# Score stacks filled by six DMAs from paired tiles in place of nine

## The diff under test

The high and the low part of Q lie side by side in one tile `QX` of 1024 columns (high in the first 512), those of K in `KX`. One DMA writes the high part of Q to the first two bands of `Qs`, one the low part to the third. For each head of a pair one DMA writes high and low K on alternating partitions of the first two bands and one writes high K into the third. `Ks` is laid out by head first (two runs of 512 columns), so a score matmul reads its two heads' 256 columns at a distance of 512 columns instead of side by side. The bytes written to the stacks are the same, rows of K are 2 KB in place of 1 KB. Four more waits in VectorE's list stand behind waits for the same values that were already passed.

```diff
+        QX, KX = ({x: sb(f"{n}{x}", [128, 1024]) for x in (1, 3)} for n in ("QX", "KX"))
+        QH, KH = ({x: t[x][:, 0:512] for x in (1, 3)} for t in (QX, KX))
+        QU, KU = ({x: t[x][:, 512:1024] for x in (1, 3)} for t in (QX, KX))
...
-            return 144 * (D // 4 + 1)
+            return 96 * (D // 4 + 1)
...
-                        for c, src in enumerate((QH[x], QU[x], QH[x])):
-                            S.op.dma_start(Qb[32 * c:32 * c + 32, :], src[r, :]).then_inc(d_st[J % 2], 16)
-                        for c, src in enumerate((KH[x], KH[x], KU[x])):
-                            for h in range(2):
-                                p, s = 32 * c + 16 * h, 32 * j + 16 * h
-                                S.op.dma_start(q3(Kb)[p:p + 16, :, 256 * h:256 * h + 256],
-                                               q3(src[:, :])[s:s + 16, :, :]).then_inc(d_st[J % 2], 16)
+                        S.op.dma_start(Qb[0:64, :], QX[x][r, 0:512].unsqueeze(1).broadcast_to([32, 2, 512])).then_inc(d_st[J % 2], 16)
+                        S.op.dma_start(Qb[64:96, :], QX[x][r, 512:1024]).then_inc(d_st[J % 2], 16)
+                        for h in range(2):
+                            s = slice(32 * j + 16 * h, 32 * j + 16 * h + 16)
+                            S.op.dma_start(Kb[32 * h:32 * h + 32, 512 * h:512 * h + 512],
+                                           KX[x][s, :].rearrange("p (b n) -> p b n", b=2)).then_inc(d_st[J % 2], 16)
+                            S.op.dma_start(Kb[64 + 16 * h:80 + 16 * h, 512 * h:512 * h + 512],
+                                           KX[x][s, 0:512]).then_inc(d_st[J % 2], 16)
...
+                    V.wait_ge(p_n1, b + 1)
+                    V.wait_ge(v_n1, 10 * b + 4)
...
-                        k2 = Ks[i][0:96, et * 512:et * 512 + 512].rearrange("p (h k) -> p h k", h=2)
+                        k2 = v2(Ks[i])[0:96, :, et * 256:et * 256 + 256]
```

More of the change, by code:

```diff
@@ L261, in build @@
         FY, MB, MC = XT, TN, AA[3]
-        QU, QH, KU, KH, CX = ({x: sb(f"{n}{x}", [128, 512]) for x in (1, 3)} for n in ("QU", "QH", "KU", "KH", "CX"))
+        QX, KX = ({x: sb(f"{n}{x}", [128, 1024]) for x in (1, 3)} for n in ("QX", "KX"))
+        QH, KH = ({x: t[x][:, 0:512] for x in (1, 3)} for t in (QX, KX))
+        QU, KU = ({x: t[x][:, 512:1024] for x in (1, 3)} for t in (QX, KX))
+        CX = {x: sb(f"CX{x}", [128, 512]) for x in (1, 3)}
         sm1, sm2, smx, smm, sme, sm3, smt = (sb(n, [128, 16]) for n in ("sm1", "sm2", "smx", "smm", "sme", "sm3", "smt"))
@@ L1065, in front @@
                     V.wait_ge(p_win, b + 1)
+                    V.wait_ge(p_n2, b + 1)
+                    V.wait_ge(v_n2, 10 * b + 4)
                     all_center(FY, sm2, v_n2)
```

## The computation

```python
q = (x @ Wq + bq).reshape(B, S, N_HEAD, HEAD_DIM).transpose(0, 2, 1, 3)
k = (x @ Wk + bk).reshape(B, S, N_HEAD, HEAD_DIM).transpose(0, 2, 1, 3)
scores = jnp.einsum('bhqd,bhkd->bhqk', q / math.sqrt(HEAD_DIM), k)
scores = scores + attention_bias          # layer 1; layer 3: causal mask
probs = jax.nn.softmax(scores, axis=-1)
```

## Where the time went without the edit

| what | value |
|---|---|
| median of three runs | 2606.48 us |
| span of the profiled execution | 2603.7 us |
| PE busy (matmul) | 2470.5 us, 95% |
| ACT busy | 2115.3 us, 81% |
| DVE busy | 2043.6 us, 78% |
| DMA packets | 178537, of them 99328 under 2 KB |
| DMA from SyncE's queue | 38.5% of 16 engines |

### Profiler output for the unedited kernel

The page is one execution under the profiler, slowest core; times in us unless marked ns, Lnnn a source line. Parts: engine busy times, 40 slices in busy tenths (PEclk is TensorE's granted clock), DMA queues, the critical chain, the costliest instruction groups (busy, mean ns, idle before and its releaser), DMA issues.

```text
span 2603.7 us, 57961 instructions
## 1 busy us (share of the span) xinstructions
PE 2470.5 (95%) x19148; PEld 2005.6 (77%) x19148; DVE 2043.6 (78%) x7387; ACT 2115.3 (81%) x4694; POOL 1536.1 (59%) x1487
## 2 busy tenths in 40 slices
PE   6878999999999999999999999999999999999987
PEld 5666778778877877887887788778878877877776
DVE  6787878788888778888787888878888888878653
ACT  2466888888898888889888888988888888888875
POOL 2566666556666656666665656666556576655421
PEclk6899999999999999999999999999999999999999
DMA  5433443333344333334443333444433344433211
GB/s 205 120 119 105 121 127 113 111 106 106 107 122 126 112 110 108 107 105 122 126 115 108 108 107 106 122 127 115 114 110 100 105 121 125 123 105 96 75 29 33
DMA packets 178537, 287.67 MB, mean 110 GB/s; under 512 B 46080, under 2 KB 99328, under 8 KB 177984
## 3 DMA queue, kind: packets, MB, share of 16 engines
q1 hardware_dynamic: 178240, 283.97, 38.5%
HBM read 174.64 MB, written 8.45 MB: 70 GB/s over the span
## 4 chain that ended last, share of the span: by engine, by line
PE 69%; DVE 15%; SPq 4%; ACT 4%; issue 3%; POOL 2%; DMA 2%; DVEq 0%; POOLq 0%; ACTq 0%
PE bank L1525 17%; PE bank L1447 12%; PE bank L1548 10%; PE bank L1538 6%; PE bank L1563 6%; PE bank L1507 6%; DVE PB L1010 4%; PE bank L1514 3%; SPq L496 3%; PE bank L1459 3%; PE bank L1701 2%; DVE bank L969 2%; PE bank L1436 2%; SPq L492 1%; DMA Ks<-KU 1%
## 5 line engine op out<-in xcount | busy, mean ns | idle before, releaser
L1249 ACT ACTIVATE PB<-PB,mx 128x256 f32<-128x256 f32 (+1 forms) x2048 | 831.4, 473 | 35.7 <-DVE mx L1010 34.7
L579 POOL TENSOR_TENSOR BT<-BT,MN 128x1024 f32<-128x1024 f32 x256 | 556.9, 2180 | 122.5 <-DMA BT<-in_bias 121.0
L1548 PE MATMUL bank<-ident,PB 128*128 128x128 f32 x3584 | 486.4, 274 | 11.5 <-ACT PT L1254 5.5
L1010 DVE CUSTOM_DVE_ANT_0 PB<-bank,BT 128x256 f32<-128x256 f32 x1024 | 372.0, 418 | 137.8 <-PE bank L1538 132.8
L1548 PEld LDWEIGHTS bank<-ident,PB 128*128 128x128 f32 x3584 | 421.6, 141 | 63.4 <-ACT PB L1249 10.6
L1447 PE MATMUL bank<-TN,WS_w 128*128 128x256 f16 x3072 | 378.8, 273 | 38.7 <-ACT BB L1275 19.6
L1538 PE MATMUL bank<-Ks,Qs 96*128 96x512 f32 (+1 forms) x1024 | 364.6, 430 | 25.5 <-DMA Ks<-KU 12.0
L1017 DVE COPY PT<-bank 128x512 f32<-128x512 f32 (+1 forms) x512 | 315.9, 617 | 87.5 <-PE bank L1548 85.8
L1447 PEld LDWEIGHTS bank<-TN,WS_w 128*128 128x128 f16 x3072 | 282.5, 98 | 120.1 <-ACT BB L1275 35.4
L1254 ACT ACTIVATE PT<-bank 128x512 f32<-128x512 f32 (+1 forms) x512 | 272.3, 532 | 94.9 <-PE bank L1548 90.6
L1010 DVE CUSTOM_DVE_ANT_0 PB<-bank,caus 128x128 f32<-128x128 f32 (+1 forms) x1024 | 306.6, 350 | 42.3 <-PE bank L1538 42.2
(11 more groups left out here) (285 smaller groups left out, 4735.9 us busy)
## 6 DMA issues: line engine op xcount, KB each, us to landing
BT<-in_bias SPq DMA_DIRECT2D x256, 512.0 KB, 4.3
Qs<-QH SPq DMA_DIRECT2D x512, 64.0 KB, 2.4
Ks<-KH SPq DMA_DIRECT2D x1024, 32.0 KB, 2.0
Qs<-QU SPq DMA_DIRECT2D x256, 64.0 KB, 2.4
Ks<-KU SPq DMA_DIRECT2D x512, 32.0 KB, 2.0
XT<-in_xT SPq DMA_DIRECT2D x32, 256.0 KB, 2.8
X<-in_x SPq DMA_DIRECT2D x32, 256.0 KB, 2.9
AB<-ada_rows SPq DMA_DIRECT2D x32, 256.0 KB, 3.7
```

Of the source, the lines that this page charges most:

```text
L579: G.op.tensor_tensor(v2(BT[k % 4]), v2(BT[k % 4]), MN[:, :].unsqueeze(1).broadcast_to([128, 2, 512]), ALU.add).then_inc(g_bt, 1)
L1010: V.op.tensor_tensor_reduce(PB[(2 * D + q) % 6][:, h * 256:h * 256 + w], bS[q][:, h * w:h * w + w], plus, -1.0, 3.0e38, ALU.add, ALU.min, ...
L1249: S.op.activation(o, o, ACT.Exp, scale=-1.0, bias=mx[u.layer][:, c:c + 1]).then_inc(a_exp, 1)
L1548: last = T.op.transpose(bP[h][:, c * 128:c * 128 + 128], PB[(2 * u.D + q) % 6][:, h * 256 + k * 128:h * 256 + k * 128 + 128], ident[:, :])
```

## Measured

The edit hardly moved the run time (-0.42%).

The changed kernel took 2597.49 us (median of 6 runs, 2594.97 to 2601.45) beside 2607.05 us for the kernel before (6 runs): a ratio of 0.9958, 95% interval 0.9944 to 0.9971. That is 9.6 us faster, and clear of the noise, though about half of what the prediction named.

What follows compares the result with a forecast made beforehand. The prediction took TensorE as the bound, busy for 2470.5 of 2603.7 us. It counted 18 us back from the 32.8 us of waits for stacks, with no other gain or cost, and named 2588 us, range 2568 to 2605 us.

Steps and rivals of the forecast that it cites:

- A stack of six issues is complete 1.8 us sooner: SyncE's in-order queue: nine issues of about 0.6 us cost 5.4 us, six about 3.6 us, so stacks complete 1.8 us sooner.
- Most waits for stacks go: TensorE idled for stacks 41 times, 0.8 us a time; a lead of 1.8 us should remove most of these waits.
- Of the 32.8 us of waits a bit over half comes back, 18 us: TensorE's idle time for stacks: 18 us of 32.8 us regained, some waits being replaced by waits for VectorE or ScalarE.
- A third of the 104 us that the issues hold on the chain is a bound, 35 us: SyncE's issues and the last landing on the chain: a third fewer issues shortens that part by 35 us, only partly regained.
- In the middle the path through TensorE stays: Middle of the program: the path through TensorE stays, so no more gain is expected there.
- The extra waits of VectorE cost nothing: VectorE's list: the added waits are passed already and cost nothing.
- The danger: 768 score matmuls take 20 ns more each, some DMAs issue twice as long: 15 us more, about 2622 us; slower, chance 0.09.

## Looking back

### Why the prediction was right on the side and the range, and too large in size

The main cause of the 9.6 us is the number of DMA issues per stack (the copies of Q and K from which one group's scores are made) on SyncE's in-order queue. Each costs about 0.6 us there whatever it carries (32 to 128 KB), so six in place of nine complete a stack 1.9 us sooner (7.46 to 5.55 us), and the score matmuls that had waited for their stack no longer do: TensorE's idle time for stacks went from 32.8 to 0.4 us. It was shown from both sides. The old kernel with six of its nine issues, one of the three products of the scores left out, took 2598.48 us (0.9972 of before), and the changed kernel with the old layout of K put back took 2596.6 us (0.996), while the new layout with nine issues took 2603.0 us (0.9987). In the traces the changed kernel's lead grows where the old one had waited: at the 961st score matmul it was 9.4 us ahead, and the matmul lane of the kernel before, TensorE without its weight loads, had waited 9.1 us for stacks up to there. Two rivals fall by numbers on record. The count of DMA packets does not go with the time: the new layout with nine issues had 153961 (178537 before) and took 2603.0 us, the old layout with six had 166244 and took 2596.6 us. Nor is it the granted clock of TensorE: where its mean over the run was 0.984, the kernel before took 2601.16 to 2606.04 us and the changed kernel 2594.97 and 2596.0 us.

How the waits for stacks in the kernel before fell on TensorE's two lanes, weight loads (PEld) and matmuls (PE), is in the view of its tile Ks:

```profile
who waited for it (us, times):
  DVE PB L1010: 175.0, 136
  PEld bank L1538: 20.7, 26
  PE bank L1538: 12.0, 15
```

Point by point:

- *A stack of six issues is complete 1.8 us sooner, as an issue costs 0.6 us.* This held: 1.9 us. The DMA that writes 64 rows from a broadcast source took 0.595 us (median) to issue, like every other, and landed in 2.6 us.
- *Most waits for stacks go, as the 1.8 us exceed the mean wait of 0.8 us.* This held, and more fully than said: one wait of 41 was left.
- *Of the 32.8 us of waits a bit over half comes back, 18 us.* This is the term that was mis-sized. The 32.8 us add up two lanes of one engine, weight load and matmul, which wait for the same stack side by side: 20.7 us stood on the weight loads of 26 stacks, and 12.0 us on the matmuls of 15 of these. In the other 11 the matmul lane showed no idle time while the weight load waited. The matmul lane's 12.0 us is the size that the gain of 9.6 us answers to. In the profiles PE's idle time, span less busy, fell by 6.3 us (133.2 to 126.9) and its modelled busy time by 2.7 us, 9.0 us together. That division is not firm: in the two other kernels with six issues idle time fell by 10.4 and 9.3 us while busy time rose by 2.5 and 1.0 us.
- *A third of the 104 us that the issues hold on the chain is a bound, 35 us.* As a bound it was true and of no use. The issues' 104 us left the chain, and PE's work took their place there (69% to 75%): the path beside them was little shorter.
- *In the middle the path through TensorE stays, so no more is to be had there.* Read as "nothing beyond the waits for stacks", this held: 9.4 us of lead beside 9.1 us of waits. Read as "no gain in the middle", it missed. The lead grew along the whole program: 1.8 us by the 65th score matmul, 5.9 us by the 513th, 8.9 us by the 993rd.
- *The extra waits of VectorE cost nothing.* They were not run apart, but nothing speaks against it: with six issues the kernel without them took 2598.48 us, those with them 2597.49 and 2596.6 us.
- *The danger: the matmul that reads two separate runs of 256 columns takes 20 ns more, and the new DMAs take long to issue.* Neither came. The 768 score matmuls over 512 columns took 445 ns in the mean before and after.

No more that is clear of the noise was to be won on this road. With three issues per stack (part of the scores left out) a stack took 3.91 us and the kernel 2593.92 us, 0.9956 of before (0.9943 to 0.9968), beside 0.9958 with six. The other way it is steep: with the Q copies halved, twelve issues and the same bytes, the kernel took 2730.31 us, 4.7% more: in the profile the matmul lane idled 94 us more, and its work took 35 us longer at a lower granted clock (0.971 in place of 0.984). The kernel before stood at the bend of this curve, where a stack had 14 us (the median from the score that frees the buffer to the one that needs it) and used some 2.6 us of delay and 7.46 us of its own length. By these medians that leaves room, and yet 34 of 256 stacks landed less than 0.2 us ahead of their score matmul.

The Trainium skill, page "DMA: Bandwidth & Descriptors", section "Rules for kernel authors", advises to coalesce many small transfers into one large one, since under 64 KB one pays mostly overhead. The traces agree: in the changed kernel a 32 KB part landed 2.1 us after its issue and a 128 KB one 2.6 us, for the same 0.6 us of the queue. Whether that overhead lies where someone waits is another matter: with three issues per stack there was less of it again, and nothing clear of the noise was won.

What stays open: the layout alone gave 0.05% to 0.22% with nine issues. Its stacks were 0.2 us shorter and the matmul lane waited 9.3 us for them in place of 12.0, which points to the same cause, but this was not run apart. The first score matmul started at 72.8 us in the changed kernel's profile and at 77.3 before; since it started at 76 to 77 us in every other kernel here, that lead, of which 1.8 us was left by the 65th, belongs to the one execution, not to the change.

### What to carry to other kernels

Before a queue's waits are added up as a gain, take them from one lane: a weight load and its matmul wait for the same thing. Here the gain of 9.6 us followed the matmul lane's 12.0 us and not the 32.8 us of both. The curve of time against a transfer's length has a bend where the last wait goes. Beyond it nothing clear of the noise was won (three issues beside six). Short of it the cost per issue grew, as late transfers brought on further waits and longer stretches at the lower clock (twelve issues beside nine). Pairing two tiles so that one DMA does the work of two was worth its issue slots; the layout of the target added nothing once the waits were gone (0.996 of before without it, 0.9958 with it).

### What the runs showed of the hardware that was not expected

The issue time of a DMA on SyncE's queue hardly knew its size or shape: medians of 0.59 to 0.62 us for 32, 64 and 128 KB, for a broadcast source and for a destination of alternating partitions. The DMAs that write high K took 612 ns in rows of 1 KB and 589 ns in rows of 2 KB, and 617 and 592 ns with paired tiles. But for the last parts of K the same step was 593 to 589 and 595 to 591 ns, so the row length alone does not make the difference, and its cause stays open.

Three more issues per stack cost over ten times what three fewer gave: 123 us against 9.6 us. Part of it was the clock: with twelve issues TensorE ran at 1.2 GHz for 157 us in place of 85 us, and twelve times between 260 and 2520 us of the program the clock fell at the end of an idle stretch of 1.8 to 2.5 us (after six more such stretches it did not).
